# A graph layer with top-k edges: which load comes first, and where the rest of the first group of x is multiplied

## The chip, the cores and the metric

One core of a Trainium2 chip runs the kernel. The metric is the device time in microseconds, as the median of the runs.

## The reference

For 8192 nodes with 128 features, a dense 8192 x 8192 adjacency matrix is turned into weights, each row is reduced to its 350 largest values, and the result multiplies a projected feature matrix:

```python
sim = jnp.tanh(adj * simlar)                 # simlar is adj itself
filt = sim * (adj > 0).astype(sim.dtype)
vals, idx = jax.lax.top_k(filt, T)           # T = 350
...
h2 = jnp.tanh(h @ W_proj + b_proj)
feat = jax.nn.relu(new_adj @ (h2 @ W_gcn) + b_gcn)
...
x = _layernorm(x + feat, axis=-1)
```

## The kernel before

The kernel works through 8 blocks of 1024 output rows. In each block the adjacency matrix comes as 16 tiles (t) of 128 partitions x 4 chunks (c) x 1024 columns, held in a ring of 8 slots. VectorE (DVE) clamps and squares a tile or part of it (or clamps only, and ScalarE squares), ScalarE (ACT) takes the tanh, and TensorE (PE) multiplies it with the hidden features of group t as stationary operand: `accT += hid[t, c].T @ ring[t, c]`, in f32, two halves of 512 columns for each chunk. The product with W_gcn comes after the sum over all tiles. VectorE also counts positive values in each row; the selection of the 350 largest runs only if a row has more (for these inputs no row has). GpSimd helps with the normalisation of the finished block.

The hidden features `hid[q] = tanh(x_q @ W_proj + b_proj)` are made on the way in block 0, 512 nodes (a group q of four 128-column pieces) at a time: TensorE multiplies (`hidden(q)`, L829), VectorE adds the bias (L545), ScalarE takes the tanh (L392). Group 0 is made in two parts, `FIRST_PARTS`: its first 128 columns, and the other 384 (called the rest). `first_hidden(n)` on TensorE is L838, `add_first_bias(n)` on VectorE L533, `first_hidden(n)` on ScalarE L387. A product of chunk c of tile 0 needs piece c of group 0, so chunk 0 needs the first part and chunks 1 to 3 need the rest (`first_rows`).

In block 0 the tiles in `CHUNKED` are loaded and worked chunk by chunk, and tile 0 in half chunks of 512 columns: `square_halves` on VectorE (the square is L550), `tanh_halves` on ScalarE (L404), and the branch for t == 0 of `aggregate` on TensorE (L870). Every engine works its list strictly in the order written, and a wait in it holds what stands behind.

Two queues carry the first loads. SyncE's queue: `first_sb` (W_proj and the first 128 columns of x, 128 KB, L306), then the first halves of chunks 0 and 1 (L309, 256 KB each), group 1 of x (L289, 256 KB), the first halves of chunks 2 and 3, and the rest of the data in the order of use. ScalarE's queue: `second_sb` (bias and the other 384 columns, 256 KB, L477), then the second halves of chunks 0 to 3 (L479).

The order on TensorE at the start: six warm-up products on ones (`WARM_UP[0]`, L963); a wait for `first_sb`, the first part's product; a wait for `second_sb`, the rest's three products; three warm-up products (`WARM_UP[1]`, L969); then tile 0: chunks 0 and 1 in four half products, `hidden(1)`, chunks 2 and 3, and on to tile 1. The order on VectorE: first part's bias, the squares of chunk 0's halves, the rest's bias, the squares of the halves of chunks 1 and 2 and the first of chunk 3, the bias of group 1, the last half. ScalarE has the tanhs in the same order.

Of the kernel before, what the change touches and what calls it, by code (L numbers as in the profile page):

```python
# [5 lines left out]
P = 128  # L6
D = 128
TOPK = 350
EPS = 1e-5
IB = 1024  # L10
TC = 4
# [8 lines left out]
DVE_SQUARES = (0, 2, 4, 8, 12)  # L20

CHUNKED = (0, 1, 2, 3, 4, 5, 6)

# [3 lines left out]

WARM_UP = (6, 3)

# [8 lines left out]
def top_k_graph_layer(  # L38
# [29 lines left out]
    with ExitStack() as ctx:  # L68
# [18 lines left out]

        first_sb = sb("first_sb", [P, 2 * D], F32)
        second_sb = sb("second_sb", [P, TC * D], F32)

        gcn_sb = sb("gcn_sb", [P, 2 * D], F32)
        wp_sb, bias_p = first_sb[:, 0:D], second_sb[:, 0:D]
        wg_sb, bias_g = gcn_sb[:, 0:D], gcn_sb[:, D:2 * D]
# [58 lines left out]
        chunk_squared = sem("chunk_squared")  # L152
        halves_loaded = [sem(f"half_loaded{n}") for n in range(TC * BANKS)]
        half_squared = sem("half_squared")
        half_filtered = sem("half_filtered")
        act_chunk_squared = sem("act_chunk_squared")
# [63 lines left out]
        AMID = {3: {1: 3}, 4: {1: 4}}  # L220
        AMID_HALVES = {(3, 0): 1}

# [21 lines left out]

        def half_chunk(c, a):

            return ring[:, 0, c, a * BANK:(a + 1) * BANK]

# [37 lines left out]
        @block.sync  # L286
        def _(sp):
            def load_xT(q):
                sp.dma_start(hid[:, q, :], xT_tiles[q]).then_inc(xT_loaded[q], 16)  # L289

            def load_chunk(t, c):
                sp.dma_start(ring[:, t, c, :], adj_tiles[0, t, :, c, :]).then_inc(chunk_loaded[t, c], 16)

            def load_tile(b, t, freed):
                s = t % R
                T = b * NT + t
                if freed:

                    sp.wait_ge(bank_product, BANKS * (T - R + 1))
                    sp.wait_ge(paired, T - R + 1)  # L300
                sp.dma_start(ring[:, s, :, :], adj_tiles[b, t]).then_inc(tile_loaded[s], 16)

            def load_x(source, groups):
                sp.dma_start(x_sb[:, 0:groups, :], source).then_inc(x_loaded, 16)

            sp.dma_start(first_sb[:, :], first_consts).then_inc(first_loaded, 16)  # L306
            for c in range(TC):

                sp.dma_start(half_chunk(c, 0), adj_tiles[0, 0, :, c, 0:BANK]).then_inc(halves_loaded[BANKS * c], 16)  # L309
                if c == 1:  # L310
                    load_xT(1)
            for t in range(1, NT):
                for q in XT_AHEAD.get(t, ()):
                    load_xT(q)
                if t in CHUNKED:
                    for c in range(TC):
                        load_chunk(t, c)
                else:
                    load_tile(0, t, t >= R)
            for b in range(1, NIB):  # L320
                for t in range(NT):
# [12 lines left out]

            with sp.If(chosen > 0):

                sp.wait_ge(piece_product, NPIECES)
                sp.wait_ge(paired, NIB * NT)
                sp.wait_ge(piece_added, NPIECES)
                with sp.Fori(0, NIB) as b:  # L340
                    with sp.Fori(0, GROUPS) as k:
                        r = b * GROUPS + k
                        sp.wait_ge(added, EPILOGUES + r)
                        for t in range(NT):
                            sp.dma_start(cols.rearrange("p (t c i) -> p t c i", t=NT, c=TC)[:, t],
                                         adj_tiles[b, t, :, :, bass.ds(k * P, P)]).then_inc(cols_loaded, 16)
                        load_x(x_rows[b, :, bass.ds(k, 1), :], 1)
            sp.wait_ge(last_stored, 16)
# [35 lines left out]
        def _(act):  # L384
# [9 lines left out]

            def tanh_halves():
                first_hidden(0)
                for c in range(TC):
                    for a in range(BANKS):
                        last = c == TC - 1 and a == BANKS - 1
                        if last:  # L400
                            act.wait_ge(squared, 1)
                        else:
                            act.wait_ge(half_squared, BANKS * c + a + 1)
                        nc.scalar.activation(half_chunk(c, a), half_chunk(c, a), ACT.Tanh).then_inc(  # L404
                            filtered if last else half_filtered, 1)
                        if (c, a) == (0, 1):
                            first_hidden(1)
                        if (c, a) in AMID_HALVES:
                            hidden(AMID_HALVES[c, a])

# [46 lines left out]
            def block_steps(b, parity):  # L457
                first = b == 0
                for t in range(NT):
                    if first and t in CHUNKED:  # L460
                        if t == 0:
                            tanh_halves()
                        else:
                            tanh_chunks(t, AMID.get(t, {}))
                        if t == 1:
                            act.dma_start(gcn_sb[:, :], gcn_consts).then_inc(gcn_loaded, 16)
                    else:
                        tanh_tile(b, t)
# [7 lines left out]

            act.dma_start(second_sb[:, :], second_consts).then_inc(second_loaded, 16)  # L477
            for c in range(TC):
                act.dma_start(half_chunk(c, 1), adj_tiles[0, 0, :, c, BANK:IB]).then_inc(halves_loaded[BANKS * c + 1], 16)  # L479
            for b in range(NIB):  # L480
# [47 lines left out]
        def _(dve):  # L528
# [23 lines left out]

            def square_halves():
                add_first_bias(0)
                for c in range(TC):
                    for a in range(BANKS):
                        dve.wait_ge(halves_loaded[BANKS * c + a], 16)
                        last = c == TC - 1 and a == BANKS - 1
                        square(half_chunk(c, a), squared if last else half_squared)
                        if (c, a) == (0, 1):  # L560
                            add_first_bias(1)
                        if (c, a) in AMID_HALVES:
                            add_hidden_bias(AMID_HALVES[c, a])

# [85 lines left out]
            def block_steps(b, parity):  # L650
                first = b == 0
                for t in range(NT):
                    if first and t in CHUNKED:
                        if t == 0:
                            square_halves()
                        else:
                            square_chunks(t, AMID.get(t, {}))
# [21 lines left out]

            dve.wait_ge(second_loaded, 16)  # L680
            for b in range(NIB):
# [140 lines left out]
        def _(pe):  # L822
# [10 lines left out]
            def first_hidden(n):  # L833
                part = FIRST_PARTS[n]
                for c in range(part.start // D, part.stop // D):
                    source = first_sb[:, D:2 * D] if c == 0 else second_sb[:, c * P:(c + 1) * P]
                    at = c * D - part.start
# [4 lines left out]
            def aggregate(b, t, parity, first):  # L842
                if first and t > 0:
                    pe.wait_ge(hidden_ready, t)
# [12 lines left out]
                for a, c in by_bank if t in (0, NT - 1) and not chunks else by_chunk:  # L857
                    if t == 0 and chunks:
                        if (c, a) in ((0, 0), (1, 0)):
                            pe.wait_ge(first_rows, c + 1)  # L860
                        if c == TC - 1 and a == BANKS - 1:
                            pe.wait_ge(filtered, 1)
                        else:
                            pe.wait_ge(half_filtered, BANKS * c + a + 1)
                    elif chunks and a == 0:
                        if c < TC - 1:
# [6 lines left out]
                    if c == TC - 1:  # L873
                        last.then_inc(bank_product, 1)
                    if first and t == 0 and (c, a) == (1, BANKS - 1):
                        hidden(1)
# [88 lines left out]
            first_hidden(0)  # L965
            pe.wait_ge(second_loaded, 16)
            first_hidden(1)
            for _ in range(WARM_UP[1]):
# [69 lines left out]
```

## Time and profile before

| | us |
|---|---|
| median of 3 runs | 923.76 |
| lowest and highest of them | 923.41, 923.79 |
| profiled execution, its own time | 923.54 |
| its span, first to last instruction | 921.7 |
| TensorE busy | 913.8 |
| VectorE, ScalarE, GpSimd busy | 846.9, 815.4, 186.8 |
| HBM bytes read over the span | 277.09 MB, 305 GB/s with the writes |

TensorE is the busiest engine by far. Busy shares are averages over the whole span, so the part that the change touches, the first 12 us, has to be read from the timelines. An f32 product shows as two instructions (passes) on TensorE. "PEld" is TensorE's load of stationary operands, which runs ahead of the passes; "SPq" and "ACTq" are the instructions by which SyncE and ScalarE issue transfers.

### The profile page before, as it was taken

To read this page: it belongs to the slowest core of one execution; us is meant where nothing else is said; L and a number is where in the kernel's file an instruction comes from. 1 tells how busy PE (TensorE), PEld (TensorE's weight loads), DVE (VectorE), ACT (ScalarE), POOL (GpSimd) and SP (SyncE) were. 2 spreads that over 40 slices of the span, in tenths; PEclk is the share of its full clock that TensorE was granted. 3 is DMA by queue.
4 is the path that set the end of the run, shared out by engine and by line. 5 is a ranking of instruction groups with operands and counts; after the bars stand their busy time and mean duration, and the time that the engine had idled before them with its cause. 6 is when DMAs were issued, how large, how long until landed. Compare 5 with 4: busy or idle time off the path is not lost.

```text
span 921.7 us, 6377 instructions
## 1 busy us (share of the span) xinstructions
PE 913.8 (99%) x2460; PEld 434.5 (47%) x2460; DVE 846.9 (92%) x460; ACT 815.4 (88%) x342; POOL 186.8 (20%) x84
## 2 busy tenths in 40 slices
PE   8999999999999999999999999999999999999997
PEld 4555444444444444444444444444444444456545
DVE  6899999998999989989899998989989898998974
ACT  6999998999898998979899699897989799896981
POOL 0000000091003700055000640008200091001901
PEclk9999999999999999999999999999999999999999
DMA  9999998789887898878988789887988879887500
GB/s 350 405 423 430 407 377 309 284 318 338 307 321 276 312 344 301 299 286 328 328 309 316 274 313 344 301 299 287 335 320 309 318 274 338 323 297 281 198 23 25
DMA packets 41329, 281.73 MB, mean 306 GB/s; under 512 B 3024, under 2 KB 19664, under 8 KB 25808
## 3 DMA queue, kind: packets, MB, share of 16 engines
q1 hardware_dynamic: 32224, 275.72, 80.2%
q10 hardware_dynamic: 9072, 5.57, 2.0%
q8 instruction: 21, 0.34, 0.1%
q14 instruction: 12, 0.10, 0.0%
HBM read 277.09 MB, written 4.19 MB: 305 GB/s over the span
## 4 chain that ended last, share of the span: by engine, by line
PE 98%; DMA 1%; DVE 0%; issue 0%; POOL 0%; ACT 0%; POOLq 0%; SPq 0%; DVEq 0%
PE accT L870 83%; PE accT L881 10%; PE turned L915 1%; PE last_acc L881 1%; PE accT L829 1%; PE turned L829 1%; DMA ring<-adj_tiles 1%; PE turned L933 0%; POOL rstd L371 0%; DVE ring L550 0%; DVE bn L702 0%; ACT ring L404 0%; DVE y_sb L698 0%; DVE y_sb L694 0%; POOLq L375 0%
## 5 line engine op out<-in xcount | busy, mean ns | idle before, releaser
L870 PE MATMUL accT<-ring,hid 128*128 128x512 f32 x1792 | 772.0, 592 | 1.0 <-ACT ring L404 1.0
L870 PEld LDWEIGHTS accT<-ring,hid 128*128 128x128 f32 x1792 | 339.1, 190 | 422.0 <-issue 420.2
L436 ACT ACTIVATE ring<-ring 128x4096 f32<-128x4096 f32 x121 | 435.5, 3617 | 23.5 <-DVE ring L550 20.5
L432 ACT ACTIVATE ring<-ring 128x4096 f32<-128x4096 f32 x84 | 303.2, 3609 | 47.5 <-DVE ring L580 44.7
L599 DVE SCALAR_TENSOR_TENSOR pair_mark<-ring 128x4096 bf16<-128x4096 f32 x60 | 265.1, 4418 | 27.4 <-issue 21.0
L580 DVE TENSOR_SCALAR ring<-ring 128x4096 f32<-128x4096 f32 x84 | 190.1, 2285 | 0.0
L550 DVE SCALAR_TENSOR_TENSOR ring<-ring 128x4096 f32<-128x4096 f32 (+2 forms) x57 | 182.8, 3222 | 3.3 <-DMA ring<-adj_tiles 2.9
L279 POOL TENSOR_TENSOR neg_mean<-moments,pool_const 128x8 f32<-128x8 f32 x7 | 15.1, 2156 | 689.0 <-DVE moments L647 689.0
L606 DVE TENSOR_TENSOR marks<-marks,pair_mark 128x4096 bf16<-128x4096 bf16 x60 | 137.5, 2292 | 2.0
L881 PE MATMUL accT<-ring,hid 128*128 128x512 f32 (+1 forms) x256 | 104.2, 540 | 0.0
L881 PEld LDWEIGHTS accT<-ring,hid 128*128 128x128 f32 x256 | 45.0, 191 | 35.5 <-issue 31.3
L265 POOL TENSOR_TENSOR rstd<-var_eps,pool_const 128x8 f32<-128x8 f32 (+1 forms) x8 | 41.0, 5119 | 0.6
L268 POOL TENSOR_TENSOR newton<-newton,rstd 128x8 f32<-128x8 f32 (+1 forms) x8 | 30.0, 3755 | 0.6
L272 POOL TENSOR_TENSOR newton<-newton,pool_const 128x8 f32<-128x8 f32 (+1 forms) x8 | 30.0, 3755 | 0.6
L420 ACT ACTIVATE ring<-ring 128x1024 f32<-128x1024 f32 x24 | 25.0, 1054 | 2.4 <-DVE ring L550 1.9
L881 PEld LDWEIGHTS last_acc<-ring,hid 128*128 128x128 f32 x128 | 21.4, 191 | 11.9
L631 DVE TENSOR_TENSOR y_sb<-turned,gcn_sb 128x1024 f32<-128x1024 f32 x7 | 8.6, 1223 | 19.4 <-PE turned L915 19.4
L451 ACT ACTIVATE norm_sb<-y_sb,shift,rstd 128x128 f32<-128x128 f32 x56 | 22.2, 478 | 0.0
L881 PE MATMUL last_acc<-ring,hid 128*128 128x128 f32 x128 | 21.7, 274 | 0.0
L599 DVE SCALAR_TENSOR_TENSOR marks<-ring 128x4096 bf16<-128x4096 f32 x4 | 17.7, 4418 | 0.0
L274 POOL TENSOR_TENSOR rstd<-newton,rstd 128x8 f32<-128x8 f32 (+1 forms) x8 | 15.9, 1992 | 0.6
L263 POOL TENSOR_TENSOR var_eps<-moments,pool_const 128x8 f32<-128x8 f32 (+1 forms) x8 | 15.9, 1992 | 0.0
(73 smaller groups left out, 211.1 us busy)
## 6 DMA issues: line engine op xcount, KB each, us to landing
ring<-adj_tiles SPq DMA_DIRECT2D x121, 2048.0 KB, 7.8
ring<-adj_tiles SPq DMA_DIRECT2D x24, 512.0 KB, 13.9
x_sb<-x SPq DMA_DIRECT2D x8, 512.0 KB, 9.0
hid<-xT_tiles SPq DMA_DIRECT2D x15, 256.0 KB, 14.3
out<-norm_sb ACTq DMA_DIRECT2D x7, 512.0 KB, 8.9
ring<-adj_tiles SPq DMA_DIRECT2D x4, 256.0 KB, 6.5
ring<-adj_tiles ACTq DMA_DIRECT2D x4, 256.0 KB, 6.3
second_sb<-second_consts ACTq DMA_DIRECT2D x1, 256.0 KB, 3.3
```

Source lines behind the costliest of these rows:

```text
L265: nc.gpsimd.tensor_tensor(rstd0[:, g], var_eps[:, g], minus_half, ALU.pow).then_inc(pool_step, 1)
L268: nc.gpsimd.tensor_tensor(newton[:, 1, g], newton[:, 0, g], rstd0[:, g], ALU.mult).then_inc(pool_step, 1)
L272: nc.gpsimd.tensor_tensor(newton[:, 3, g], newton[:, 2, g], three_halves, ALU.add).then_inc(pool_step, 1)
L420: done = nc.scalar.activation(ring[:, t, c, :], ring[:, t, c, :], ACT.Tanh)
L432: nc.scalar.activation(ring[:, t % R, :, :], ring[:, t % R, :, :], ACT.Square).then_inc(act_squared, 1)
L436: nc.scalar.activation(ring[:, t % R, :, :], ring[:, t % R, :, :], ACT.Tanh).then_inc(filtered, 1)
L550: nc.vector.scalar_tensor_tensor(out=part, in0=part, scalar=0.0, in1=part, op0=ALU.max, op1=ALU.mult).then_inc(done, 1)
L580: nc.vector.tensor_scalar(ring[:, s, :, :], ring[:, s, :, :], 0.0, None, ALU.max).then_inc(squared, 1)
L599: nc.vector.scalar_tensor_tensor(out=target[:, :, :], in0=tiles[:, :, 0, :], scalar=-1.0, in1=tiles[:, :, 1, :], op0=ALU.mult, op1=ALU.is_ ...
L606: nc.vector.tensor_tensor(marks[:, :, :], marks[:, :, :], pair_mark[:, :, :], ALU.add).then_inc(added_up, 1)
L870: last = nc.tensor.matmul(accT[:, parity, a, :], hid[:, t, c * D:(c + 1) * D], ring[:, t % R, c, a * BANK:(a + 1) * BANK], start=(t == 0 a ...
L881: return nc.tensor.matmul(piece_accumulator(n), hid[:, t, c * D:(c + 1) * D], ring[:, t % R, c, k0 * P:(k0 + ks) * P], start=(t == 0 and c ...
```

## The change

`first_sb` now holds W_proj, the bias and the first 128 columns of x (192 KB instead of 128), `second_sb` only the other 384 columns (192 KB instead of 256). `second_sb` moves from the first place on ScalarE's queue to the second place on SyncE's, and the first half of chunk 0 from that place to the first on ScalarE's; the other loads keep their queue and order. On TensorE the rest's three products move from before the second warm-up to behind the product of the first half of chunk 0, together with the wait for `second_sb`; the second warm-up has six products instead of three. VectorE waits for `first_sb` instead of `second_sb` at its start. The half chunks are now listed in `CUTS`, numbered 0 to 7, and semaphores and functions are renamed with that (`half_chunk` becomes `cut`, `halves_loaded` `cut_loaded`); the order of the work on VectorE and ScalarE stays: `FIRST_CUT` is 1 and `AMID_CUTS` names half chunk 6, the places that the rest's bias and group 1's bias had. On the host the arrays are laid out to match.

```diff
--- before.py
+++ after.py
@@ -19,13 +19,15 @@
+CUTS = [(c, a * BANK, (a + 1) * BANK) for c in range(TC) for a in range(BANKS)]
...
-WARM_UP = (6, 3)
+WARM_UP = (6, 6)
@@ -85,11 +87,11 @@
-        first_sb = sb("first_sb", [P, 2 * D], F32)
-        second_sb = sb("second_sb", [P, TC * D], F32)
+        first_sb = sb("first_sb", [P, 3 * D], F32)
+        second_sb = sb("second_sb", [P, (TC - 1) * D], F32)
...
-        wp_sb, bias_p = first_sb[:, 0:D], second_sb[:, 0:D]
+        wp_sb, bias_p = first_sb[:, 0:D], first_sb[:, D:2 * D]
@@ -218,7 +220,9 @@
-        AMID_HALVES = {(3, 0): 1}
+        AMID_CUTS = {len(CUTS) - 2: 1}
+
+        FIRST_CUT = len(CUTS) - 7
@@ -304,10 +312,11 @@
             sp.dma_start(first_sb[:, :], first_consts).then_inc(first_loaded, 16)
-            for c in range(TC):
-
-                sp.dma_start(half_chunk(c, 0), adj_tiles[0, 0, :, c, 0:BANK]).then_inc(halves_loaded[BANKS * c], 16)
-                if c == 1:
+            sp.dma_start(second_sb[:, :], second_consts).then_inc(second_loaded, 16)
+
+            for n in range(len(CUTS) - 6, len(CUTS), 2):
+                sp.dma_start(cut(n), cut_source(n)).then_inc(cut_loaded[n], 16)
+                if n == len(CUTS) - 6:
                     load_xT(1)
@@ -392,21 +401,19 @@
-            def tanh_halves():
+            def tanh_cuts():
                 first_hidden(0)
...
+                for n in range(len(CUTS)):
+                    if n == len(CUTS) - 1:
+                        act.wait_ge(squared, 1)
+                        nc.scalar.activation(cut(n), cut(n), ACT.Tanh).then_inc(filtered, 1)
+                    else:
+                        act.wait_ge(cut_squared, n + 1)
+                        nc.scalar.activation(cut(n), cut(n), ACT.Tanh).then_inc(cut_filtered, 1)
+                    if n == FIRST_CUT:
+                        first_hidden(1)
+                    if n in AMID_CUTS:
+                        hidden(AMID_CUTS[n])
@@ -474,9 +481,8 @@
-            act.dma_start(second_sb[:, :], second_consts).then_inc(second_loaded, 16)
-            for c in range(TC):
-                act.dma_start(half_chunk(c, 1), adj_tiles[0, 0, :, c, BANK:IB]).then_inc(halves_loaded[BANKS * c + 1], 16)
+            for n in [*range(len(CUTS) - 6), *range(len(CUTS) - 5, len(CUTS), 2)]:
+                act.dma_start(cut(n), cut_source(n)).then_inc(cut_loaded[n], 16)
@@ -550,17 +556,15 @@
-            def square_halves():
+            def square_cuts():
                 add_first_bias(0)
...
+                for n in range(len(CUTS)):
+                    dve.wait_ge(cut_loaded[n], 16)
+                    square(cut(n), squared if n == len(CUTS) - 1 else cut_squared)
+                    if n == FIRST_CUT:
+                        add_first_bias(1)
+                    if n in AMID_CUTS:
+                        add_hidden_bias(AMID_CUTS[n])
@@ -677,7 +681,7 @@
-            dve.wait_ge(second_loaded, 16)
+            dve.wait_ge(first_loaded, 16)
@@ -833,14 +837,17 @@
-                    source = first_sb[:, D:2 * D] if c == 0 else second_sb[:, c * P:(c + 1) * P]
+                    source = first_sb[:, 2 * D:3 * D] if c == 0 else second_sb[:, (c - 1) * P:c * P]
...
@@ -872,7 +872,26 @@
+            def aggregate_cuts():
+
+                for n in range(len(CUTS)):
+                    c, i0, i1 = CUTS[n]
+                    if i0 == 0 and c < 2:
+                        pe.wait_ge(first_rows, c + 1)
+                    if n == len(CUTS) - 1:
+                        pe.wait_ge(filtered, 1)
+                    else:
+                        pe.wait_ge(cut_filtered, n + 1)
+                    last = nc.tensor.matmul(accT[:, 0, i0 // BANK, i0 % BANK:i0 % BANK + i1 - i0],
+                                            hid[:, 0, c * D:(c + 1) * D], cut(n),
+                                            start=(c == 0 and i0 % BANK == 0), stop=False)
+                    if c == TC - 1:
+                        last.then_inc(bank_product, 1)
+                    if n == 0:
+                        pe.wait_ge(second_loaded, 16)
+                        first_hidden(1)
+                    if (c, i1) == (1, IB):
                         hidden(1)
@@ -963,8 +982,6 @@
             pe.wait_ge(first_loaded, 16)
             first_hidden(0)
-            pe.wait_ge(second_loaded, 16)
-            first_hidden(1)
             for _ in range(WARM_UP[1]):
                 nc.tensor.matmul(counts[:, :], ones[:, 0:P], ones[:, :], start=True, stop=True)
             pe.wait_ge(constants_set, 2)
...
```

## Rows read from the trace of the kernel before

**Rows 1.** The page: busy time and share of TensorE; granted clock in 40 slices.
```profile
PE 913.8 (99%) x2460; PEld 434.5 (47%) x2460; DVE 846.9 (92%) x460; ACT 815.4 (88%) x342; POOL 186.8 (20%) x84
...
PEclk9999999999999999999999999999999999999999
```

**Rows 2.** Chain of waits in order of time: start us, length us, engine and line.
```profile
7.34 3.67 PE accT L870 x8
11.01 0.89 PE turned L829 x8
...
82.78 89.27 PE accT L870 x208
...
911.06 0.68 PE turned L933 x6
```

**Rows 3.** Timeline of TensorE: start, length, line, count [idle before, releaser].
```profile
1.32 2.74 PE L963 MATMUL counts<-ones 128*128 128x512 bf16 x6 [1.32 <-POOL ones L352]
3.86 0.76 PE L838 MATMUL last_acc<-first_sb 128*128 128x128 f32 x2
4.41 1.23 PE L838 MATMUL turned<-first_sb,second_sb 128*128 128x128 f32 x6
5.48 0.81 PE L969 MATMUL counts<-ones 128*128 128x512 bf16 x3
7.34 3.67 PE L870 MATMUL accT<-ring,hid 128*128 128x512 f32 x8 [1.05 <-ACT ring L404]
10.85 1.05 PE L829 MATMUL turned<-first_sb,hid 128*128 128x128 f32 x8
11.74 3.60 PE L870 MATMUL accT<-ring,hid 128*128 128x512 f32 x8
```

**Rows 4.** Timeline of TensorE's operand loads.
```profile
3.82 0.50 PEld L838 LDWEIGHTS last_acc<-first_sb 128*128 128x128 f32 x2 [0.66 <-DMA first_sb<-first_consts]
...
8.98 0.34 PEld L870 LDWEIGHTS accT<-ring,hid 128*128 128x128 f32 x2 [0.52 <-issue]
...
11.63 0.30 PEld L870 LDWEIGHTS accT<-ring,hid 128*128 128x128 f32 x2
```

**Rows 5.** Timeline of VectorE.
```profile
4.73 0.29 DVE L533 TENSOR_TENSOR hid<-last_acc,second_sb 128x128 f32<-128x128 f32 x1 [4.73 <-PE last_acc L838]
5.84 1.29 DVE L550 SCALAR_TENSOR_TENSOR ring<-ring 128x512 f32<-128x512 f32 x2 [0.82 <-DMA ring<-adj_tiles]
7.05 0.55 DVE L533 TENSOR_TENSOR hid<-turned,second_sb 128x384 f32<-128x384 f32 x1
7.52 1.28 DVE L550 SCALAR_TENSOR_TENSOR ring<-ring 128x512 f32<-128x512 f32 x2
10.16 1.90 DVE L550 SCALAR_TENSOR_TENSOR ring<-ring 128x512 f32<-128x512 f32 x3 [1.36 <-DMA ring<-adj_tiles]
11.97 0.68 DVE L545 TENSOR_TENSOR hid<-turned,second_sb 128x512 f32<-128x512 f32 x1
```

**Rows 6.** DMA issues: tensor, queue, count, KB, us from issue to landing.
```profile
second_sb<-second_consts ACTq DMA_DIRECT2D x1, 256.0 KB, 3.3
first_sb<-first_consts SPq DMA_DIRECT2D x1, 128.0 KB, 3.0
```

**Rows 7.** Timeline of the issuing queues: start us, length us, line, tensor.
```profile
0.74 0.39 SPq L306 DMA_DIRECT2D first_sb<-first_consts  x1
...
0.76 0.41 ACTq L477 DMA_DIRECT2D second_sb<-second_consts  x1
...
1.19 0.89 SPq L309 DMA_DIRECT2D ring<-adj_tiles  x2
```

**Rows 8.** Timeline of ScalarE.
```profile
6.57 1.23 ACT L404 ACTIVATE ring<-ring 128x512 f32<-128x512 f32 x2 [1.20 <-DVE ring L550]
7.70 0.51 ACT L387 ACTIVATE hid<-hid 128x384 f32<-128x384 f32 x1
8.23 1.23 ACT L404 ACTIVATE ring<-ring 128x512 f32<-128x512 f32 x2
```

More of the change, by code:

```diff
@@ L152, in top_k_graph_layer @@
         chunk_squared = sem("chunk_squared")
-        halves_loaded = [sem(f"half_loaded{n}") for n in range(TC * BANKS)]
-        half_squared = sem("half_squared")
-        half_filtered = sem("half_filtered")
+        cut_loaded = [sem(f"cut_loaded{n}") for n in range(len(CUTS))]
+        cut_squared = sem("cut_squared")
+        cut_filtered = sem("cut_filtered")
         act_chunk_squared = sem("act_chunk_squared")
@@ L243, in first_psum, with cut, cut_source @@
             return turned[:, 0, D:TC * D] if n else last_acc[:, 0:D]
-        def half_chunk(c, a):
-            return ring[:, 0, c, a * BANK:(a + 1) * BANK]
+        def cut(n):
+            c, i0, i1 = CUTS[n]
+            return ring[:, 0, c, i0:i1]
+        def cut_source(n):
+            c, i0, i1 = CUTS[n]
+            return adj_tiles[0, 0, :, c, i0:i1]
         LAST = len(PIECES) - 1
@@ L393, in hidden @@
                                      ACT.Tanh).then_inc(hidden_ready, groups)
-            def tanh_halves():
+            def tanh_cuts():
                 first_hidden(0)
-                for c in range(TC):
[L398 to L406, printed above, removed]
-                            first_hidden(1)
-                        if (c, a) in AMID_HALVES:
-                            hidden(AMID_HALVES[c, a])
+                for n in range(len(CUTS)):
[9 more added lines that the diff above has]
+                        hidden(AMID_CUTS[n])
             def tanh_chunks(t, between):
@@ L461, in block_steps @@
                         if t == 0:
-                            tanh_halves()
+                            tanh_cuts()
                         else:
@@ L475, in block_steps @@
                         normalise(b - 1, out_rows[b - 1], GROUPS)
-            act.dma_start(second_sb[:, :], second_consts).then_inc(second_loaded, 16)
-            for c in range(TC):
-                act.dma_start(half_chunk(c, 1), adj_tiles[0, 0, :, c, BANK:IB]).then_inc(halves_loaded[BANKS * c + 1], 16)
+            for n in [*range(len(CUTS) - 6), *range(len(CUTS) - 5, len(CUTS), 2)]:
+                act.dma_start(cut(n), cut_source(n)).then_inc(cut_loaded[n], 16)
             for b in range(NIB):
@@ L551, in square @@
                                                op1=ALU.mult).then_inc(done, 1)
-            def square_halves():
+            def square_cuts():
                 add_first_bias(0)
[L555 to L563, printed above, removed]
+                for n in range(len(CUTS)):
[5 more added lines that the diff above has]
+                        add_hidden_bias(AMID_CUTS[n])
             def square_chunks(t, between):
@@ L654, in block_steps @@
                         if t == 0:
-                            square_halves()
+                            square_cuts()
                         else:
@@ L842, in aggregate @@
             def aggregate(b, t, parity, first):
-                if first and t > 0:
+                if first and t == 0:
+                    aggregate_cuts()
+                    return
+                if first:
                     pe.wait_ge(hidden_ready, t)
@@ L857, in aggregate @@
                 for a, c in by_bank if t in (0, NT - 1) and not chunks else by_chunk:
[L858 to L865, printed above, removed]
+                    if chunks and a == 0:
                         if c < TC - 1:
@@ L874, in aggregate @@
                         last.then_inc(bank_product, 1)
-                    if first and t == 0 and (c, a) == (1, BANKS - 1):
+            def aggregate_cuts():
+                for n in range(len(CUTS)):
+                    c, i0, i1 = CUTS[n]
+                    if i0 == 0 and c < 2:
[13 more added lines that the diff above has]
+                    if (c, i1) == (1, IB):
                         hidden(1)
@@ L965, in _ @@
             first_hidden(0)
-            pe.wait_ge(second_loaded, 16)
-            first_hidden(1)
             for _ in range(WARM_UP[1]):
@@ L1024 @@
         "xT_tiles": np.ascontiguousarray(x.T.reshape(D, n // (TC * P), TC * P).transpose(1, 0, 2)),
-        "first_consts": np.ascontiguousarray(np.concatenate([np.asarray(L0_gnn_W_proj), x.T[:, 0:P]], axis=1)),
-        "second_consts": np.ascontiguousarray(
-            np.concatenate([np.tile(np.asarray(L0_gnn_b_proj), (P, 1)), x.T[:, P:TC * P]], axis=1)),
+        "first_consts": np.ascontiguousarray(
+            np.concatenate([with_bias(L0_gnn_W_proj, L0_gnn_b_proj), x.T[:, 0:P]], axis=1)),
+        "second_consts": np.ascontiguousarray(x.T[:, P:TC * P]),
         "gcn_consts": with_bias(L0_gnn_W_gcn, L0_gnn_b_gcn),
```

## The prediction, made before the change was run

> In what follows the eight half chunks of tile 0 are numbered 0 to 7 in the order in which they are used (chunk 0 first half, chunk 0 second half, chunk 1 first half, ...); "rest" means the columns 128 to 511 of group 0 of x, whose three products give the stationary operands of half chunks 2 to 7.
>
> **What bounds the kernel now.** The page's busy line comes first: TensorE (PE) is busy for 913.8 of 921.7 us, VectorE for 846.9, ScalarE for 815.4 [rows 1]. Then the chain of waits, in order of time. From 7.34 us on it is an unbroken run of TensorE pieces, each beginning where the one before ended, up to 911.74 us (911.06 plus 0.68); the long piece at 82.78 is one of them [rows 2]. So a microsecond by which TensorE's work is moved at the start moves the end by a microsecond, and nothing later gives it back. The change touches only the first 12 us, and there the question is not when the first product starts, but whether TensorE is kept busy from then on.
>
> The timelines of the first 12 us answer that. Half chunks 0 to 3 are multiplied from 7.34 to 10.85, eight passes (two for each f32 product) at 3.51/8 = 0.44 us, then the eight passes for group 1 of x, then half chunk 4 at 11.74 [rows 3]. Two places have almost no slack. Half chunk 2 gets its weights at 8.98, right behind its tanh, for a product due at 7.34 + 4 x 0.44 = 9.10. Half chunk 4 gets them at 11.63 for a product at 11.74 [rows 3, 4]. Behind half chunk 4 stands a transfer: VectorE had nothing to do for 1.36 us before 10.16, when that load landed [rows 5].
>
> **What the change cannot bring.** Half chunk 4 comes no sooner. Ahead of it on SyncE's queue there are now 128 + 256 + 256 + 256 = 896 KB (first load, half chunks 0 and 2, group 1 of x), and after the change 192 + 192 + 256 + 256 = 896 KB; on ScalarE's queue the positions of half chunks 1, 3, 5 and 7 each have the same 256 KB in front. So it lands near 10.1 again, and whatever is gained before it, TensorE waits there: at best it gains the 0.11 us between 11.63 and 11.74.
>
> **Step 1, the start of half chunk 0's product.** It is called the first product from here on. The first load grows from 128 to 192 KB. Now it is issued at 0.74 and lands 3.0 us later, at 3.74; the load of 256 KB issued at 0.76 on the other queue lands 3.3 us later, at 4.06 [rows 6, 7]. So 128 KB more cost 0.32 us, and 64 KB more at least nothing and at most that; I take half, 0.16. The first weights then load at 3.98 in place of 3.82 [rows 4], the first bias is added at 4.73 + 0.16 = 4.89 and takes 0.29, so VectorE is free at 5.18 [rows 5]. Half chunk 0 is now issued at 1.19, and VectorE waits 0.82 us for it until 5.84 [rows 5, 7]. In its new place, first on ScalarE's queue at 0.76 with 256 KB, it does what the second load does now, and lands at 4.06: ahead of 5.18. From the start of its square to its tanh it is 0.73 us (5.84 to 6.57), from there to the product 0.77 (6.57 to 7.34) [rows 3, 5, 8]. The first product starts at 5.18 + 0.73 + 0.77 = 6.68, a gain of 0.66 us. Half chunk 1 keeps its place, has landed by 6.49 (two squares run in one piece from 5.84 in 1.29 us), and is not needed before 8.2. Bounds with 0 and 0.32 for the load: 6.52 and 6.84.
>
> The row says that what counts for half chunk 0 is what stands ahead of it on its queue. The Trainium skill, in "DMA: Bandwidth & Descriptors", section "Issuing engines are not separate DMA queues", says that transfers from all issuing engines interleave on the same 16 DMA engines and that another issuing engine only saves issue time. By that alone it would gain the 0.43 us between the issues at 1.19 and 0.76, land at 5.41, the first product would start at 6.91, and the sum below would be 0.23 higher.
>
> The three added warm-up products lie in the wait for half chunk 0. They begin some 0.55 us (4.41 less 3.86 [rows 3]) behind the passes for the first 128 columns, which move to 4.02: at 4.57. Now the first six take 2.74 us, 0.46 each, the three from 5.48 on 0.81 together, 0.27 each [rows 3]. If the pace changes by 5.48 again, two are done at the old pace by 5.49 and four at the new one: they end at 6.57, and cost nothing. Without that cover (all six at the old pace) they end at 7.31, and that is then the start of half chunk 0's product.
>
> **Step 2, the three products that are moved.** Now they run at 4.41, while TensorE has nothing else to do [rows 3]. Afterwards they stand between half chunks 0 and 1, on the path: six passes at 0.89/8 = 0.11 us [rows 2], 0.67 us. That alone eats the gain of step 1. And it makes a new wait, because other things hang on them. VectorE adds the bias of the rest behind the square of half chunk 1 and must now wait there for TensorE; queued behind it on VectorE are the squares of half chunks 2 and 3. ScalarE's tanh of the rest waits for that bias, and queued behind it are the tanhs of half chunks 2 and 3. TensorE's product of half chunk 2 waits for both. Step by step: the first product from 6.68, two passes, 7.56. From the start of the eight passes at 10.85 to the bias add behind them at 11.97 it is 1.12 us [rows 3, 5]; for six passes 0.22 less, 0.90: the bias of the rest starts at 8.46, where now it starts at 7.05 [rows 5]. To the square of half chunk 2 it is 0.47 (7.05 to 7.52): 8.93. To its tanh 0.71 (7.52 to 8.23): 9.64; over the tanh of the rest (0.65 from bias to tanh, 0.53 to the next) it is 9.64 as well [rows 5, 8]. From the tanh to its weights 0.75 (8.23 to 8.98), and from weights to pass 0.04 (3.82 to 3.86): 10.43 [rows 3, 4]. TensorE has finished half chunk 1 at 7.56 + 0.67 + 0.88 = 9.11, so it sits idle for 1.3 us.
>
> **Sum.** The product of half chunk 2 starts at 10.43 instead of 9.10: 1.33 us late. From there on nothing is late on its own account. The square of half chunk 3 ends near 10.2, when half chunk 4 has landed, so VectorE squares 4 to 6 as now; TensorE comes to half chunk 4 at 13.08 (10.43 + 4 x 0.44 + 0.89), and that has been ready for it since 11.63 [rows 4]. The bias of group 1, half chunk 7 behind it and the tiles after are set by TensorE and move with it. The second load lands near 5.8, with 384 KB on SyncE's queue as half chunk 0 has now, against a need at 7.5. So the profiled execution, 923.54 us for its span of 921.7 (1.84 lie around the span), becomes 924.87. The median of the runs is 0.22 above it: 925.09, 0.14% more. A measurement of this kernel can tell some 0.2%, 1.85 us, from no change, so the forecast is no change by that bound, on the slower side. With the bounds of step 1 the sum is +1.17 to +1.49.
>
> **Rivals.** *The wait does not arise.* For it speaks that VectorE and ScalarE both have gaps here. For half chunk 2 to be in time, its chain of 3.75 us (6.68 to 10.43) would have to start by 5.35, 1.3 us sooner than step 1 gives; the landing of the first load speaks against it. The time is then 923.66 to 923.76, since half chunk 4 holds the rest. That is also the case in which the change does what it says and moves nothing. Chance 0.06.
>
> *The first product is not early.* If half chunk 0 lands as late as now, or the warm-ups all run at the old pace, it starts at about 7.3, and the same chain from there gives half chunk 2 at 11.06: +1.96, 925.7, at the bound of slower. For half chunk 0 the second load's 3.3 us speak against it. Chance 0.10; half of it above the bound.
>
> *The clock.* This ends slower. TensorE now has one idle stretch of 1.05 us at 6.29, and its passes behind it are at 0.44 us, so the faster of its two rates (2.4 GHz) was kept [rows 3]. The page's row of granted clock has its top digit throughout [rows 1], so the pace of the passes is what shows the rate. After the change there would be 1.3 us idle at 9.1, longer than that. If the pace falls there, it has to be won back: at the start it took from 1.32 until 5.48 at most, 4.2 us at half pace, so some 2.1 us are lost: +3.4, 927.2. It decides at the first pass behind the idle stretch. The Trainium skill, "TensorE: Matmul & The Clock Gate", section "A second HAM failure mode: psum-queue depth-cycling", describes a kernel whose rate swung because TensorE was idle for short times between groups of products. No stretch of this trace shows that. Chance 0.06.
>
> **How the numbers follow.** The forecast has 0.77, the rivals 0.06, 0.10 and 0.06; 0.01 stays for a gain that I see no mechanism for. Slower by over 0.2% (above 925.6): 0.06 from the clock, 0.05 from a late first product, 0.02 from the forecast's own far end, 0.13. Faster: 0.01. Within: 0.86. The range from 923.7 to 925.9 takes in the rival without a wait, the bounds of step 1 and the late first product, and leaves out the clock.
>
> **What would show it.** Step 1 is right if half chunk 0's square starts near 5.2 behind the bias, without a wait for a transfer, and the first product near 6.7. Step 2 is right if VectorE's bias of the rest starts near 8.5 with a wait for TensorE before it, and the eight passes of group 1 start near 12.2 with TensorE idle for 1.0 to 1.5 us before half chunk 2. The argument on half chunk 4 is wrong if its square starts well before 10.0. The whole is wrong if TensorE's passes behind the idle stretch are at 0.85 us, or if TensorE waits again behind 12 us.

## The result and the profile after

| | before | after |
|---|---|---|
| median of 22 runs, us | 923.68 | 924.90 |
| lowest and highest, us | 923.21, 924.63 | 924.52, 926.99 |
| profiled execution, its own time, us | 923.54 | 925.23 |
| its span, us | 921.7 | 923.4 |
| TensorE busy, us | 913.8 | 915.0 |

The change makes the kernel 1.22 us slower: ratio 1.0015, 95% interval 1.0009 to 1.0021. The forecast was 1.33 us, 925.1 in all. The profiled execution is 0.33 us above the median of its kernel, so its trace shows a little more than the usual loss. In the timelines a matmul's end is modelled, so the step from one start to the next tells the pace, and not the printed length.

TensorE's timeline after the change (start, length, line, count, idle before it and what ended that), to be read against [rows 3]:

```profile
4.81 1.91 PE L986 MATMUL counts<-ones 128*128 128x512 bf16 x6
6.83 1.10 PE L886 MATMUL accT<-ring,hid 128*128 128x512 f32 x2
7.77 0.83 PE L842 MATMUL turned<-first_sb,second_sb 128*128 128x128 f32 x6
8.43 1.02 PE L886 MATMUL accT<-ring,hid 128*128 128x512 f32 x2
10.60 1.96 PE L886 MATMUL accT<-ring,hid 128*128 128x512 f32 x4 [1.14 <-ACT ring L412]
12.39 1.05 PE L833 MATMUL turned<-first_sb,hid 128*128 128x128 f32 x8
```

Half chunk 0 is multiplied from 6.83 instead of 7.34 (L886 is now the line of tile 0's products, L842 of group 0's). The rest's six passes follow at 7.77, half chunk 1 at 8.43, and then TensorE waits 1.14 us for ScalarE, until 10.60. Where it had reached group 1 at 10.85 before, it now does so at 12.39. VectorE's timeline, against [rows 5]:

```profile
5.14 0.29 DVE L539 TENSOR_TENSOR hid<-last_acc,first_sb 128x128 f32<-128x128 f32 x1 [5.14 <-PE last_acc L842]
5.34 0.68 DVE L556 SCALAR_TENSOR_TENSOR ring<-ring 128x512 f32<-128x512 f32 x1
6.69 0.69 DVE L556 SCALAR_TENSOR_TENSOR ring<-ring 128x512 f32<-128x512 f32 x1 [0.66 <-DMA ring<-adj_tiles]
8.63 0.56 DVE L539 TENSOR_TENSOR hid<-turned,first_sb 128x384 f32<-128x384 f32 x1 [1.26 <-PE turned L842]
9.11 1.28 DVE L556 SCALAR_TENSOR_TENSOR ring<-ring 128x512 f32<-128x512 f32 x2
10.63 1.89 DVE L556 SCALAR_TENSOR_TENSOR ring<-ring 128x512 f32<-128x512 f32 x3 [0.23 <-DMA ring<-adj_tiles]
```

The bias of the rest, at 7.05 before, is added at 8.63, behind 1.26 us of waiting for TensorE; half chunk 2's square comes behind it, at 9.11 instead of 7.52. The chain of waits in order of time (start, length, what) goes through just these steps:

```profile
0.74 3.44 DMA first_sb<-first_consts
...
5.02 1.70 PE counts L986 x6
...
6.83 1.10 PE accT L886 x2
7.93 0.68 PE turned L842 x6
...
8.63 0.56 DVE hid L539
9.19 0.61 DVE ring L556
...
9.82 0.64 ACT ring L412
...
10.60 1.96 PE accT L886 x4
12.55 0.89 PE turned L833 x8
```

Behind 10.60 it is an unbroken run of TensorE again, as in [rows 2]. Its last piece has the length that it had, and starts at 912.60 instead of 911.06:

```profile
912.60 0.68 PE turned L952 x6
```

The 1.54 us at group 1 (12.39 less 10.85) are the 1.54 us at the end (912.60 less 911.06). Nothing in between gave any of it back. The DMA issues (tensor, queue, count, KB, us to landing; the last is half chunk 4, issued at 2.60), against [rows 6]:

```profile
first_sb<-first_consts SPq DMA_DIRECT2D x1, 192.0 KB, 3.4
ring<-adj_tiles ACTq DMA_DIRECT2D x1, 256.0 KB, 3.9
...
second_sb<-second_consts SPq DMA_DIRECT2D x1, 192.0 KB, 5.3
...
ring<-adj_tiles SPq DMA_DIRECT2D x1, 256.0 KB, 8.0
```

### The profile page after: what moved, and what is told of

Same layout as the page of the kernel before. It is cut to its first block, busy times and chain, and to the rows that moved or that the text cites. A ratio compares the mean times of both kernels' runs of the same rounds, so it can differ in the third digit from the quotient of the medians.

```text
span 923.4 us, 6383 instructions
## 1 busy us (share of the span) xinstructions
PE 915.0 (99%) x2463; PEld 434.4 (47%) x2463; DVE 846.7 (92%) x460; ACT 815.6 (88%) x342; POOL 186.8 (20%) x84
## 4 chain that ended last, share of the span: by engine, by line
PE 98%; DVE 0%; DMA 0%; issue 0%; POOL 0%; ACT 0%; POOLq 0%; DVEq 0%
PE accT L870 83%; PE accT L900 10%; PE turned L934 1%; PE last_acc L900 1%; PE accT L833 1%; PE accT L886 1%; PE turned L833 1%; DMA first_sb<-first_consts 0%; PE counts L986 0%; PE turned L952 0%; POOL rstd L380 0%; PE last_acc L842 0%; DVE bn L706 0%; PE turned L842 0%; ACT ring L412 0%
```

## The experiments

Differences below are between the median of a kernel and that of the kernel before, run beside it on the same chip. "As after" means 1.22 us above before. In the order below, the first four ran on one chip, the next three on a second and the last two on a third; the chip of the result above is not on record. Each 95% interval reaches some 0.8 to 0.9 us to either side. Only products alone and three warm-ups have an interval that leaves out no difference from before; where smaller differences are read, the reading rests on the trace beside them.

**Loads alone.** The new loads stay; the rest's products go back ahead of tile 0, behind a second warm-up of three.

```diff
-WARM_UP = (6, 6)
+WARM_UP = (6, 3)
...
-                    if n == 0:
-                        pe.wait_ge(second_loaded, 16)
-                        first_hidden(1)
...
             for _ in range(WARM_UP[1]):
                 nc.tensor.matmul(counts[:, :], ones[:, 0:P], ones[:, :], start=True, stop=True)
+            pe.wait_ge(second_loaded, 16)
+            first_hidden(1)
```

> Loads of the change kept, the rest's three products put back ahead of tile 0 (behind the three warm-ups). Theory, that the place of the products makes the loss: the second load lands near 6.5, the products run 6.5 to 7.3, half chunk 0 is multiplied from 7.25, VectorE's bias of the rest starts near 7.45 without a wait of its own, half chunk 2 is multiplied from 9.4, the passes of group 1 start at 11.2 (before 10.85, after 12.39) and the time is 0.3 to 0.4 us above before. Rival, that the loads in their new order make the loss: as after, 1.2 us above before. Rival, a fallen clock: neither.

Measured: 923.78 against 923.52, 0.26 us above before; ratio 1.0002 (0.9993 to 1.0011), 11 runs from 922.87 to 925.22. TensorE's timeline of its profiled execution, which took 923.39 us:

```profile
4.57 1.17 PE L983 MATMUL counts<-ones 128*128 128x512 bf16 x3
5.63 0.94 PE L842 MATMUL turned<-first_sb,second_sb 128*128 128x128 f32 x6
6.59 3.93 PE L886 MATMUL accT<-ring,hid 128*128 128x512 f32 x8
10.36 1.05 PE L833 MATMUL turned<-first_sb,hid 128*128 128x128 f32 x8
```

Without the products behind half chunk 0 TensorE has no idle stretch, and most of the loss is gone. In this execution it is even early: group 1 at 10.36, where before has 10.85. The second load landed at 5.6 here and at 6.5 in after's trace, with the same loads in the same order, and half chunk 0's product stands right behind what waits for it. So the gain differs between executions, and the median shows none.

**Products alone.** The loads are those of before; the rest's products move behind half chunk 0's, and the second warm-up has six.

```diff
-WARM_UP = (6, 3)
+WARM_UP = (6, 6)
...
             first_hidden(0)
-            pe.wait_ge(second_loaded, 16)
-            first_hidden(1)
...
+                    if first and t == 0 and (c, a) == (0, 0):
+                        pe.wait_ge(second_loaded, 16)
+                        first_hidden(1)
```

> Loads as before, only the rest's three products moved behind the product of half chunk 0 (and six warm-ups). Theory: half chunk 0 starts at 7.34 as before, the bias of the rest near 9.1, half chunk 2 at 7.34 + 3.75 = 11.1 instead of 9.1, the time 1.9 to 2.0 us above before, more than the whole change costs. Rival, that only the 0.67 us of the three products count: 0.7 above before. Rival, that the loads make the loss: at before.

Measured: 925.55 against 923.52, 2.03 us above before; ratio 1.0020 (1.0011 to 1.0029). This is more than the whole change costs: the move makes the loss without the new loads, and by the two differences they win back 0.81 us of it. The edit also raises the second warm-up to six, but TensorE waits 0.66 us behind it, so in this trace it is not on the path. TensorE's timeline:

```profile
7.79 1.10 PE L870 MATMUL accT<-ring,hid 128*128 128x512 f32 x2 [0.66 <-ACT ring L404]
8.72 0.83 PE L838 MATMUL turned<-first_sb,second_sb 128*128 128x128 f32 x6
...
11.56 1.96 PE L870 MATMUL accT<-ring,hid 128*128 128x512 f32 x4 [1.14 <-ACT ring L404]
13.35 1.05 PE L829 MATMUL turned<-first_sb,hid 128*128 128x128 f32 x8
```

and VectorE's bias of the rest:

```profile
9.59 0.56 DVE L533 TENSOR_TENSOR hid<-turned,second_sb 128x384 f32<-128x384 f32 x1 [2.01 <-PE turned L838]
```

Half chunk 0 starts later than expected in this execution (7.79; its load landed 5.1 us after its issue at 1.19), but the chain from there to half chunk 2 is 11.56 less 7.79 = 3.77 us, as in after (10.60 less 6.83 = 3.77).

**The rest's bias and tanh behind half chunk 2.** One number, for VectorE and ScalarE alike.

```diff
-        FIRST_CUT = len(CUTS) - 7
+        FIRST_CUT = len(CUTS) - 6
```

> The change, with the rest's bias on VectorE and its tanh on ScalarE behind half chunk 2 instead of behind half chunk 1. Theory: the square and the tanh of half chunk 2 leave the chain that TensorE waits for; bias at 8.6 as after, tanh of the rest at 9.2, half chunk 2 multiplied from 9.9 instead of 10.60, idle stretch 0.5 instead of 1.1, and the time 0.6 to 0.7 us below after, 0.5 to 0.6 above before. Rival, that half chunk 2 waits for its load and not for the chain: as after.

Measured: 924.08 against 923.52, 0.56 us above before, 0.66 below after by the two differences; ratio 1.0006 (0.9997 to 1.0015). The square and the tanh of half chunk 2 were in the chain and can be taken out of it; the trace shows that, while the 0.66 alone lies inside the intervals. TensorE's timeline:

```profile
4.54 2.77 PE L986 MATMUL counts<-ones 128*128 128x512 bf16 x6
7.10 1.09 PE L886 MATMUL accT<-ring,hid 128*128 128x512 f32 x2
...
10.06 1.98 PE L886 MATMUL accT<-ring,hid 128*128 128x512 f32 x4 [0.34 <-ACT hid L396]
```

The chain is now 10.06 less 7.10 = 2.96 us. But the trace shows something else that was not expected: the six warm-ups took 2.77 us and ended only when half chunk 0's product began, while the tanh of half chunk 0 on ScalarE was over at 6.41:

```profile
5.78 0.63 ACT L412 ACTIVATE ring<-ring 128x512 f32<-128x512 f32 x1 [0.29 <-DVE ring L556]
```

**Three warm-ups.** The change, with three products in the second warm-up.

```diff
-WARM_UP = (6, 6)
+WARM_UP = (6, 3)
```

> The change, with three products in the second warm-up instead of six. Theory: the warm-ups lie in a wait, half chunk 0 starts near 6.8 as after and the time is after's within 0.1 us. Rival, that six are on the path (in after's chain they end 0.11 us before half chunk 0's product): half chunk 0 sooner and the time lower by up to 0.1. Rival, that three are too few for the faster rate: passes of 0.85 us at 6.8, and the time over 1 us above after.

Measured: 924.63 against 923.52, 1.11 us above before; ratio 1.0014 (1.0005 to 1.0023). That is 0.11 below after, too little to tell from none. Two of its eleven executions took 926.05 and 926.18; whether their passes ran at the slower rate, as the third expectation has it, no trace shows. In its trace half chunk 0 starts at 6.50 behind its tanh, with 0.85 us idle between the warm-ups and the product:

```profile
4.48 1.17 PE L986 MATMUL counts<-ones 128*128 128x512 bf16 x3
6.50 1.10 PE L886 MATMUL accT<-ring,hid 128*128 128x512 f32 x2 [0.85 <-ACT ring L412]
```

**Three warm-ups, with the rest behind half chunk 2.** The same number in the kernel with the late bias, whose trace had shown the six on the path.

```diff
-WARM_UP = (6, 6)
+WARM_UP = (6, 3)
```

> The change with the rest's bias and tanh behind half chunk 2 and three products in the second warm-up. In the trace with six (rest behind half chunk 2) those took 2.77 us and ended at the start of half chunk 0's product, 7.10, whose tanh was done at 6.4. If they are on the path: half chunk 0 starts near 6.5, the time is 0.3 to 0.5 below that kernel, 0.1 to 0.3 above before. If they are not: the same as that kernel, 0.56 above before.

Measured: 923.95 against 923.79, 0.16 above before; ratio 1.0004 (0.9995 to 1.0013). That is 0.40 less than with six by the two differences, which lies inside the intervals and compares two chips. It fits the trace above and the times with six: seven executions from 923.80 to 924.18, four from 924.56 to 924.68, and the profiled one, in which the warm-ups held half chunk 0, is one of the four. So the warm-ups seem to be on the path in part of the executions. The profiled execution was the slowest of its eleven (925.73; nine of them lie between 923.79 and 924.37), and shows what the three gave up. TensorE's timeline:

```profile
4.61 1.49 PE L986 MATMUL counts<-ones 128*128 128x512 bf16 x3
6.63 2.04 PE L886 MATMUL accT<-ring,hid 128*128 128x512 f32 x2 [0.53 <-ACT ring L412]
8.47 1.49 PE L842 MATMUL turned<-first_sb,second_sb 128*128 128x128 f32 x6
...
11.16 1.98 PE L886 MATMUL accT<-ring,hid 128*128 128x512 f32 x4 [0.17 <-ACT hid L396]
```

and the view by windows for the stretch behind the warm-ups (length; busy us of TensorE, its operand loads, VectorE, ScalarE and GpSimd with counts; granted clock, DMA share, GB/s):

```profile
6.60:9.95 3.35, 3.32 (x9) 2.32 (x10) 1.12 (x2) 1.26 (x2) 0.00 (x0) 1.00 1.06 401
```

Half chunk 0 and the rest's passes ran at the slower rate: half chunk 0's two passes and the step to the next took 8.47 less 6.63 = 1.84 us, in after's trace 7.77 less 6.83 = 0.94, and the rest's six 9.75 less 8.47 = 1.28 instead of 0.66. TensorE had done the three warm-ups and then waited 0.53 us. From 11.16 on the four passes take 1.98, the pace of the other traces. The window's granted clock reads 1.00 all the same. That is no measurement: the trace's record of the granted clock begins only at 10.18 us, where the pace rises (at 5.24 in before's trace), and the view prints 1.00 for the time ahead of it. So at the start the step between the passes tells the rate, and that column does not.

**Group 1 later, in the loads-only kernel.** A try at a version that beats both: group 1 of x is loaded behind half chunk 6, multiplied behind half chunk 5, its bias and tanh stand behind half chunk 7.

```diff
-                if n == len(CUTS) - 6:
-                    load_xT(1)
+            load_xT(1)
...
-        AMID_CUTS = {len(CUTS) - 2: 1}
+        AMID_CUTS = {len(CUTS) - 1: 1}
...
-                    if (c, i1) == (1, IB):
+                    if (c, i1) == (2, IB):
```

> The loads-only kernel, with group 1 of x loaded behind half chunk 6 instead of ahead of half chunk 4, its products behind half chunk 5 instead of half chunk 3, its bias and tanh behind half chunk 7. Theory, that half chunk 4's landing holds TensorE once the first product is early: it lands 0.5 us sooner than in the loads-only kernel (256 KB less ahead of it on its queue), TensorE runs without a gap from half chunk 0 near 6.6, tile 1 starts near 15.5 (before 16.07), and the time is 0.2 to 0.5 us below before. Rival, that something else holds TensorE (the square and tanh of half chunks 2 and 3): as the loads-only kernel, 0 to 0.3 above before.

Measured: 924.44 against 923.79, 0.65 above before; ratio 1.0008 (0.9999 to 1.0017). Neither expectation was met: by the two differences it is 0.39 slower than the loads-only kernel, on another chip and inside the intervals. **The same edit on before** was run beside it, and missed its expectation too:

```diff
-                if c == 1:
-                    load_xT(1)
+            load_xT(1)
...
-        AMID_HALVES = {(3, 0): 1}
+        AMID_HALVES = {(3, 1): 1}
...
-                    if first and t == 0 and (c, a) == (1, BANKS - 1):
+                    if first and t == 0 and (c, a) == (2, BANKS - 1):
```

> The kernel before, with group 1 of x loaded behind half chunk 6, multiplied behind half chunk 5, bias and tanh behind half chunk 7. Theory: half chunk 4 lands 0.5 sooner, but the product of half chunk 0 still starts near 7.3 and TensorE has no gap to give back, so the time is within 0.1 us of before. Rival, that half chunk 4's landing holds the kernel before as well in most executions: 0.2 to 0.4 below before.

Measured: 924.26 against 923.79, 0.47 above before; ratio 1.0008 (0.9999 to 1.0017). VectorE's timeline in this kernel:

```profile
13.79 0.69 DVE L544 TENSOR_TENSOR hid<-turned,second_sb 128x512 f32<-128x512 f32 x1 [2.36 <-PE turned L828]
14.40 4.62 DVE L549 SCALAR_TENSOR_TENSOR ring<-ring 128x1024 f32<-128x1024 f32 x4
```

and the first product of tile 1 on TensorE:

```profile
16.84 2.38 PE L869 MATMUL accT<-ring,hid 128*128 128x512 f32 x5 [0.49 <-ACT ring L419]
```

This is the mechanism of the change once more, made by the experimenter: VectorE reached the bias of group 1 2.36 us before TensorE had multiplied it, and tile 1's squares stood behind that wait in its list. TensorE then waited 0.49 us at tile 1. In the loads-only form it was 0.48 there, and the second load landed late (6.62), so that the rest's products and all behind them began late:

```profile
6.66 0.94 PE L841 MATMUL turned<-first_sb,second_sb 128*128 128x128 f32 x6 [1.25 <-DMA second_sb<-second_consts]
...
17.25 1.95 PE L869 MATMUL accT<-ring,hid 128*128 128x512 f32 x4 [0.48 <-ACT ring L426]
```

**Group 1's bias behind tile 1's first chunk.** If that reading is right, one place further back in VectorE's and ScalarE's lists takes the loss away.

```diff
-        AMID = {3: {1: 3}, 4: {1: 4}}
-        AMID_HALVES = {(3, 1): 1}
+        AMID = {1: {0: 1}, 3: {1: 3}, 4: {1: 4}}
+        AMID_HALVES = {}
```

> The kernel before with group 1 of x later, and now with its bias and tanh behind the first chunk of tile 1 instead of ahead of it. Theory: the 0.47 us that the earlier form lost against before is the wait of 2.36 us for TensorE in VectorE's list, with tile 1's squares queued behind it (TensorE then waited 0.49 at tile 1). With the bias behind the first chunk, tile 1's first product has no wait, and the time is at before within 0.15. Rival, that the later load of group 1 is the loss: 0.4 to 0.5 above before again.

Measured: 923.67 against 923.69, ratio 0.9999 (0.9988 to 1.0009). The 0.47 us are gone, with no wait at tile 1. By themselves the two medians are inside the intervals. In the traces, half chunk 0 to tile 1 takes 8.72 us here (16.42 less 7.70), 9.37 in the kernel without this edit (16.84 less 7.47) and 8.73 in before (16.07 less 7.34). TensorE's timeline:

```profile
7.70 5.39 PE L869 MATMUL accT<-ring,hid 128*128 128x512 f32 x12 [1.64 <-ACT ring L403]
...
16.42 2.74 PE L869 MATMUL accT<-ring,hid 128*128 128x512 f32 x6
```

**Half chunk 4 ahead of group 1, loads alone.** Only the order of two loads on SyncE's queue differs from the loads-only kernel.

```diff
-                if n == len(CUTS) - 6:
+                if n == len(CUTS) - 4:
                     load_xT(1)
```

> The loads-only kernel with half chunk 4 ahead of group 1 of x on SyncE's queue, the order of the work on the engines unchanged. Theory now: in the loads-only kernel TensorE waits for the landing of the second load (products from 5.63 in its trace, 6.66 in the one with group 1 later) and so does everything behind it; half chunk 4 is at most 0.1 us of it. So half chunk 4 lands near 9.3, and the time is that of the loads-only kernel within 0.2, at before within 0.3. Rival, that half chunk 4 holds TensorE in most executions: 0.3 to 0.5 below the loads-only kernel, 0.1 to 0.3 below before.

Measured: 923.67 against 923.69, ratio 0.9994 (0.9986 to 1.0003), 12 runs from 922.91 to 923.84. This is 0.28 below the loads-only kernel's difference, between the two expectations, and not told apart from before. The ratio is lower than the medians give, since two executions of before took 926.20 and 928.32. No kernel of this study beats before by more than its interval.

## Why the prediction was right, and where it was not

**The bound.** That a microsecond at the start of TensorE's run is a microsecond at the end held to the hundredth for this loss in the two traces: 1.54 at group 1, 1.54 in the last piece. For a gain it did not hold in full. In the loads-only trace TensorE is 0.49 us early at group 1 and 0.43 at tile 1 (15.64 against 16.07), but only 0.17 at the last piece (910.89 against 911.06). It lost a part near 41 us, where its operands came late from ScalarE; some 10 us earlier a tile had come late to VectorE (30.44, in before 29.37):

```profile
30.44 0.69 DVE L574 TENSOR_SCALAR ring<-ring 128x1024 f32<-128x1024 f32 x1 [2.04 <-DMA ring<-adj_tiles]
...
40.86 0.30 PEld L870 LDWEIGHTS accT<-ring,hid 128*128 128x128 f32 x2 [0.18 <-ACT hid L401]
```

That the second comes from the first was not tested. So in these traces the time lost at the start went through to the end, and the time won met a later wait.

**The chain of step 2** was right in each link. From half chunk 0's product to half chunk 2's the working gave 3.75 us; after's trace has 3.77 and so has the kernel with the products alone. Its links: to the bias 1.78 forecast, 8.63 less 6.83 = 1.80 found; bias to square 0.47 and 0.48; square to tanh 0.71 and 0.71; tanh to product 0.79 and 0.78. That the chain is the cause is shown from three sides. With three warm-ups and the new loads, on one chip, the products behind half chunk 0 give 924.63 and ahead of tile 0 923.78: 0.85 us, and ten of the eleven executions of the latter lie below all of the former. Adding the chain to the old loads costs 2.03. Taking half chunk 2's square and tanh out of it shortens it from 3.77 to 2.96 us in the trace, and gives back 0.66 by the medians. The rival without a wait is refuted by the 1.14 us idle.

**Step 1** came out at 6.83 against 6.68, at the edge of its bounds (6.52 to 6.84), but its term for the first load failed. "At most 0.32 us" for 64 KB more was no bound: the load took 3.4 us instead of 3.0 in after's trace. In seven traces with 192 KB it took 3.1 to 3.7, in four with 128 KB 3.0 each time, so the term is 0.1 to 0.7, not 0 to 0.32. Half chunk 0, put down at 3.3 us after its issue like the load whose place it took, needed 3.9, and landed at 4.66; it did not matter, since VectorE began its square behind the bias at 5.34 without a wait. The late start is most of the 0.2 us that the profiled execution lost beyond the working (1.54 at group 1 against 1.33). Half chunk 0 was issued 0.43 us earlier than in before and landed some 1.1 us earlier (4.66; in before 1.19 plus 4.6 is 5.8). By the rule in "DMA: Bandwidth & Descriptors" of the Trainium skill, section "Issuing engines are not separate DMA queues", the estimate was 5.41; the trace, with 4.66, does not agree. So more than the saved issue time counted; that it was the place on the queue is likely, but no run changes that place alone.

**"Half chunk 4 lands near 10.1 again"** was off by half a microsecond: 2.60 plus 8.0 is 10.6 in after, and 2.60 plus 7.2 is 9.8 in the loads-only kernel. The count of bytes ahead of it was right, but a landing of one trace was taken as fixed where it comes out 0.3 us earlier in one trace and 0.5 later in another. With it falls "at best it gains 0.11 us": in the loads-only trace TensorE reached group 1 0.49 us early, in an execution in which the loads came soon. The second load, "near 5.8", landed at 6.5.

**"The warm-ups cost nothing"** did not hold in general. In after's trace they end at 6.72, just ahead of the product at 6.83, and the view's chain runs through them; but from half chunk 0's tanh to its product it is 0.77 us there (6.06 to 6.83), as in before (6.57 to 7.34), so they took nothing that shows. In the other two traces with six they ran at the old pace to the end, 2.77 us. With the products alone half chunk 0 came later still; with the late bias they held the product from about 6.5 to 7.10. The working had this case (7.31) but gave it to a rival with 0.10. By the medians six against three is 0.40 us in the kernel with the late bias and 0.11 for the change itself, both inside the intervals.

**The clock rival** did not occur in after: the four passes behind its 1.14 us of idling take 12.39 less 10.60 = 1.79 us, 0.45 each. The trace with group 1's bias behind tile 1 has an idle stretch of 1.64 us and its passes behind it are at the faster pace too (5.39 us for twelve). The swing that the page "TensorE: Matmul & The Clock Gate" of the Trainium skill describes in its section "A second HAM failure mode: psum-queue depth-cycling" is shown by no run here: by each trace's record the rate rose once and fell only behind TensorE's last product. What does occur is that the rate has not yet risen when tile 0 begins, in the profiled execution with three warm-ups and the late bias; that the few executions of other kernels above 926 have the same cause was not shown.

The total, 1.33 forecast against 1.22 measured, is closer than its terms, and that is partly luck: in the trace the first load cost 0.2 us more than assumed, and after's median is 0.33 below its profiled execution, where the forecast had put the median 0.22 above.

## What to carry to other kernels

A product moved on an engine that works in order costs not its own time but the whole chain that hangs on it: follow its result through the lists of the other engines, with all that is queued behind each wait, until it comes back to the bound engine. Here 0.67 us of passes made a chain of 3.77 us, and the half microsecond won at the start ended as 1.54 us lost in the trace. When the bound engine has no gap behind its start, look first at what it needs next; a wait put into another engine's list is cheapest behind work that is ready anyway, as the one-line edit shows that took 0.81 us out of the chain.

## What the runs showed of the hardware that was not expected

The same load lands at different times from one execution to another: with the new loads, the second load came 4.0 to 5.4 us after its issue, with the same loads ahead of it, and half chunk 4 7.1 to 8.0 us after its own where group 1 stands ahead of it. These executions were on several chips. The three on the first chip have 4.0 to 4.4 and 7.1 to 7.4, so no run tells how much of the rest is the chip.

TensorE's faster rate (2.4 GHz) began at different times too, though the first six warm-ups look the same in every trace (2.74 us from 1.32 on). By the traces' records of the granted clock it began between 4.6 and 5.8 us in seven of the eleven, at 7.0 to 7.2 in three (products alone, the rest behind half chunk 2, group 1 later on before) and at 10.18 in one (three warm-ups with the late bias). The passes agree: six warm-ups took 2.77 us with the products alone, 1.91 in after's trace.
